# Packed attention output, folded gates and turned maxima in a four-layer transformer kernel

**Profiler page.** The page is one execution under the profiler, slowest core; times in us unless marked ns, Lnnn a source line. Parts: engine busy times, 40 slices in busy tenths (PEclk is TensorE's granted clock), DMA queues, the critical chain, the costliest instruction groups (busy, mean ns, idle before and its releaser), DMA issues.

```text
span 447.9 us, 11645 instructions; the slowest of 8 cores (444.3 to 447.9 us)
## 1 busy us (share of the span) xinstructions
PE 394.6 (88%) x4586; PEld 295.3 (66%) x4586; DVE 299.3 (67%) x904; ACT 275.3 (61%) x533; POOL 109.9 (25%) x127
## 2 busy tenths in 40 slices
PE   3697899999988888999998888899799998796985
PEld 3364665767766465676776665588568888694764
DVE  7379899798365789969743888963874444417741
ACT  1256577679754486686985387697673853624652
POOL 5155400116386480001240220000007020301100
PEclk9999699999999899999999999999999999999999
DMA  7500101325021021312110001210310000000000
GB/s 184 164 1 1 39 13 39 62 34 85 27 62 32 30 91 15 38 35 60 36 36 1 0 1 15 38 26 1 30 20 12 16 1 1 0 1 1 3 1 7
DMA packets 23071, 14.11 MB, mean 31 GB/s; under 512 B 20503, under 2 KB 21669, under 8 KB 23002
## 3 DMA queue, kind: packets, MB, share of 16 engines
q1 hardware_dynamic: 21770, 8.68, 10.3%
q0 software_dynamic: 1248, 4.69, 3.8%
HBM read 8.57 MB, written 0.07 MB: 19 GB/s over the span
## 4 chain that ended last, share of the span: by engine, by line
PE 58%; DVE 24%; ACT 8%; issue 4%; DMA 4%; POOL 2%; ACTq 0%; DVEq 0%; SPq 0%; POOLq 0%
DVE mx L1140 10%; PE ps L785 9%; PE ps L872 8%; PE ps L786 7%; PE ps L856 7%; PE ps L931 6%; PE ps L822 6%; PE ps L762 4%; DMA q_rows<-q_parts 4%; PE ps L944 3%; PE ps L942 3%; PE ps L838 2%; DVE q_parts L1154 2%; DVE mx L1136 2%; DVE q_parts L1155 1%
## 5 line engine op out<-in xcount | busy, mean ns | idle before, releaser
L964 ACT ACTIVATE probs<-ps 128x512 f32<-128x512 f32 x208 | 117.0, 593 | 45.2 <-PE ps L856 40.9
L1140 DVE TENSOR_REDUCE mx<-ps 128x1 f32<-128x512 f32 (+1 forms) x208 | 126.7, 643 | 19.7 <-PE ps L822 18.9
L822 PE MATMUL ps<-k_rows,q_rows 96*128 96x512 bf16 (+1 forms) x208 | 73.2, 376 | 8.8 <-DVE mx L1140 7.0
L1338 POOL TENSOR_TENSOR rstd<-var,half 128x1 f32<-128x1 f32 x29 | 16.1, 556 | 235.9 <-DVE var L1207 198.1
L872 PE MATMUL ps<-probs,v_unit 128*10 128x128 f32 x1664 | 58.9, 276 | 0.3 <-ACT probs L964 0.3
L856 PE MATMUL ps<-q_rows,k_rows 128*128 128x128 bf16 x576 | 50.9, 220 | 4.8 <-DMA q_rows<-q_parts 3.7
L785 PE MATMUL ps<-hT,main 128*128 128x128 f32 (+1 forms) x250 | 51.5, 288 | 2.5 <-ACT hT_tail L986 1.4
L856 PEld LDWEIGHTS ps<-q_rows,k_rows 128*128 128x128 bf16 x576 | 38.6, 98 | 20.6 <-ACT probs L964 6.8
L1343 POOL TENSOR_TENSOR hrstd<-hvar,half 128x16 f32<-128x16 f32 x13 | 38.2, 2936 | 48.9 <-DVE hvar L1272 32.6
L786 PE MATMUL ps<-hT_tail,tail 128*128 128x128 f32 (+1 forms) x250 | 48.2, 275 | 0.0
L872 PEld LDWEIGHTS ps<-probs,v_unit 128*10 128x10 f32 x1664 | 39.2, 92 | 10.7 <-issue 3.5
(11 more groups left out here) (181 smaller groups left out, 633.4 us busy)
## 6 DMA issues: line engine op xcount, KB each, us to landing
main<-in_main SPq DMA_DIRECT2D x2, 720.0 KB, 7.7
main<-in_main POOLq DMA_DIRECT2D x4, 333.5 KB, 3.3
main<-in_main POOLq DMA_DIRECT2D x4, 333.0 KB, 3.7
ada<-in_ada SPq DMA_DIRECT2D x6, 216.0 KB, 4.8
main<-in_main POOLq DMA_DIRECT2D x2, 360.0 KB, 3.8
q_rows<-q_parts SPq DMA_TRANSPOSE x36, 2.5
main<-in_main SPq DMA_DIRECT2D x2, 216.0 KB
main<-in_main POOLq DMA_DIRECT2D x2, 216.0 KB, 3.7
```

Of the source, the lines that this page charges most:

```text
L822: pe.matmul(bank[:, 0:width], q_rows[0:MROW, h, tile_cols(t)], keys[0:MROW, h, 0:width], start=True, stop=True).then_inc(max_psum, 1)
L964: act.activation(flat(probs[:, n % RING]), ps[:, KEYB + bank % 2], ACT.Exp).then_inc(key_read, 1)
L1140: dve.tensor_reduce(mx[:, t, part, step[3]:step[3] + 1], scores[:, 0:width], AX.X, ALU.max).then_inc(max_read, 1)
```

**Starting point.**

| | before |
|---|---|
| median of 3 runs | 452.73 us (451.13 to 452.73) |
| profiled execution: its own time | 450.26 us |
| profiled execution: span of the slowest core | 447.9 us (cores: 444.3 to 447.9) |
| TensorE matmuls busy | 394.6 us, 88% |
| VectorE busy | 299.3 us, 67% |
| ScalarE (ACT) busy | 275.3 us, 61% |
| GpSimd busy | 109.9 us, 25% |
| chain that ended last | PE 58%, DVE 24%, ACT 8%, issue 4%, DMA 4%, POOL 2% |
| DMA transposes of `q_rows<-q_parts` | 36, 2.5 us each from issue to landing |

**Task.**

```python
# layers 0..3; layer 1 uses RMS norms and tanh gates, layers 1 and 3 normalise q and k, layer 2 is a mixture of 4 experts
shift1, scale1, gate1, shift2, scale2, gate2 = split(silu(c) @ W_ada + b_ada, 6)
h = norm(x) * (1 + scale1) + shift1
q, k, v = heads(h @ W_qkv + b_qkv)
o = softmax(q @ k.T * 9 ** -0.5) @ v
x = x + gate1 * (o @ W_proj + b_proj)
h = norm(x) * (1 + scale2) + shift2
x = x + gate2 * (gelu(h @ W_fc1 + b_fc1) @ W_fc2 + b_fc2)     # layer 2: top 2 of 4 experts, weighted
```

**Patch.** Six things change together. Maxima of all tiles are turned by TensorE and copied by ACT. Two groups of four heads share 128 columns of the output bank: a head writes 20 output partitions instead of 10, its values beside ten columns of zeros, and the partner accumulates into the same place, so that out_copy reads 256 columns instead of 512 and two transposes remain of four, while VectorE reads the result in two halves. The gates are multiplied into W_proj and W_fc2 once per layer, by GpSimd, and the gate products and the final add of each tile are dropped. ACT stores the values with two instructions. In layer 3 the queries of tiles 1 to 3 are no longer projected. The scheduler's durations and offsets are new.

```diff
-MAX_BY_TENSOR = {(l, 0) for l in range(LAYERS)}
+MAX_BY_TENSOR = {(l, t) for l in range(LAYERS) for t in range(NT)}
...
 PARTS
-    "out_copy": (("ACT", 0.53),), "turn_out": (("PE", 0.95), ("DVE", 0.5)),
+    "out_copy": (("ACT", 0.29),), "turn_out": (("PE", 0.5), ("DVE", 0.57)),
...
 HEAD_START = {
-    "gate": -4.8, "fc1_last": -8.7, "fc2": 2.4, "pv": -38.1, "oT": -15.6, "max_split": 0.5, "xT": -23.4,
...
+    "gate": -4.8, "pv": -32.9, "max_split": 57.6, "split_k": -12.1, "table": -9.2, "pv_one": -4.6, "head_var":
...
-        v_unit = [sb(f"v_unit{n}", [P, NT, H, HD + 1]) for n in range(2)]
+        v_unit = [sb(f"v_unit{n}", [P, NT, H // PAIR, (PAIR + 1) * (HD + 1)]) for n in range(2)]
-        attn_t = sb("attn_t", [P, NG * P])
+        attn_t = sb("attn_t", [P, NG // PAIR * P])
...
+        def values_of(l, kt, g, i):
+            first_col = g % PAIR * (HD + 1)
+            return v_unit[l % 2][:, kt, g // PAIR * G + i, first_col:first_col + PAIR * (HD + 1)]
...
 PE, pv
-                            last = pe.matmul(ps[OC * i:OC * i + HD + 1, OUTB, g * P:(g + 1) * P],
-                                             v_unit[l % 2][:, kt, g * G + i, :], probs[:, n % RING, i, :],
-                                             start=(kt == kts[0]), stop=(kt == kts[-1]))
+                            last = pe.matmul(ps[OC * i:OC * i + PAIR * (HD + 1), OUTB, tile_cols(g // PAIR)],
+                                             values_of(l, kt, g, i), probs[:, n % RING, i, :],
+                                             start=(kt == kts[0] and g % PAIR == 0),
+                                             stop=(kt == kts[-1] and g % PAIR == PAIR - 1))
 PE, turn_out
-                    for g in range(NG):
+                    for g in range(NG // PAIR):
                         last = pe.transpose(ps[:, DVEB, g * P:(g + 1) * P], attn_t[:, g * P:(g + 1) * P], ident[:])
 PE, qkv (and qkv_tail alike)
-                    pe.matmul(ps[:, WIDE, 0:3 * C], hT[:, 0], w["qkv"], start=True, stop=False)
+                    cols = slice(0 if with_queries(l, step[2]) else C, 3 * C)
+                    pe.matmul(ps[:, WIDE, cols], hT[:, 0], w["qkv"][:, cols], start=True, stop=False)
 ACT, out_copy
-                    act.activation(attn_t[:], ps[:, OUTB], ACT.Copy).then_inc(out_copied, 1)
+                    act.activation(attn_t[:], ps[:, OUTB, 0:NG // PAIR * P], ACT.Copy).then_inc(out_copied, 1)
 DVE, turn_out
-                        link(dve.reciprocal(rsum[:], o[:, :, HD]))
-                        dve.tensor_tensor(o_tile[...], o[:, :, 0:HD], rsum[...], ALU.mult).then_inc(dve_read, 1)
+                        dve.reciprocal(heads_of(sums, 0), o[0][:, :, :, HD:HD + 1])
+                        link(dve.reciprocal(heads_of(sums, 1), o[1][:, :, :, HD:HD + 1]))
+                        dve.tensor_tensor(heads_of(tile, 0), o[0][:, :, :, 0:HD], heads_of(each, 0), ALU.mult)
+                        dve.tensor_tensor(heads_of(tile, 1), o[1][:, :, :, 0:HD], heads_of(each, 1),
+                                          ALU.mult).then_inc(dve_read, 1)
 DVE, proj
-                    from_bank(dve.tensor_tensor(tmp[:], ps[:, DVEB, 0:C], gate[:, l, 0], ALU.mult), *step)
-                    link(dve.tensor_tensor(xa[:], X[:, t], tmp[:], ALU.add))
+                    from_bank(dve.tensor_tensor(xa[:], ps[:, DVEB, 0:C], X[:, t], ALU.add), *step)
 DVE, fc2 (and add dropped)
-                        from_bank(dve.tensor_tensor(tmp[:], o, gate[:, l, 1], ALU.mult), "fc2_a", *step[1:])
+                        dve.tensor_tensor(X[:, step[2]], o, xa[:], ALU.add).then_inc(dve_read, 1)
 POOL
+            def fold_gates(l):
+                pool.wait_ge(w_in[l], 16 * {MOE: 2 * NT, LAST: 2}.get(l, 1))
+                pool.wait_ge(qkv_in[l], 48)
+                pool.wait_ge(act_read, max(use(ACT_BANK, "mods", l, i) for i in range(2)) + 1)
+                w, e = W[l], experts(l)
+                pool.tensor_tensor(w["proj"], w["proj"], gate[:, l, 0], ALU.mult)
+                pool.tensor_tensor(w["proj_tail"], w["proj_tail"], gate[:, l, 0], ALU.mult)
+                deep = w["w2"].rearrange("p e c n -> p (e c) n")
+                signal(pool.tensor_tensor(deep, deep, gate[:, l, 1].unsqueeze(1).broadcast_to([P, e * FC, C]), ALU.mult),
+                       gates_folded, l + 1)
+                if step in (("split_q", 1, NT - 1), ("split_q", MOE, NT - 1)):
+                    fold_gates(l)
+                if step == ("split_q", MOE, NT - 1):
+                    fold_gates(LAST)
```

More of the change, by code:

```diff
@@ L50 @@
 OC = 32
+PAIR = 2
 RING = 8
@@ L139 @@
     "pv": (("PE", 1.21),), "pv_three": (("PE", 0.96),), "pv_two": (("PE", 0.7),), "pv_one": (("PE", 0.45),),
-    "out_copy": (("ACT", 0.53),), "turn_out": (("PE", 0.95), ("DVE", 0.5)),
-    "turn_early": (("PE", 0.95), ("DVE", 0.25)), "turn_late": (("PE", 0.95), ("DVE", 1.2)),
+    "out_copy": (("ACT", 0.29),), "turn_out": (("PE", 0.5), ("DVE", 0.57)),
+    "turn_early": (("PE", 0.5), ("DVE", 0.32)), "turn_late": (("PE", 0.5), ("DVE", 1.27)),
     "share": (("DVE", 0.53), ("ACT", 0.11)), "scale_early": (("DVE", 0.3),),
-    "oT": (("PE", 0.45), ("ACT", 0.35)), "proj": (("PE", 0.56), ("DVE", 0.62)),
+    "oT": (("PE", 0.45), ("ACT", 0.35)), "proj": (("PE", 0.56), ("DVE", 0.22)),
     "logits": (("PE", 0.77), ("DVE", 0.28), ("ACT", 0.2)), "route": (("DVE", 1.83),),
     "fc1_last": (("PE", 0.38), ("ACT", 0.19)), "fc1_a": (("PE", 0.9),), "fc1_b": (("PE", 0.9), ("ACT", 0.51)),
-    "fc2_a": (("PE", 0.78),), "fc2": (("PE", 0.5), ("DVE", 0.26)), "add": (("DVE", 0.26),),
+    "fc2_a": (("PE", 0.78),), "fc2": (("PE", 0.5), ("DVE", 0.26)),
 }
@@ L152 @@
 HEAD_START = {
-    "gate": -4.8, "fc1_last": -8.7, "fc2": 2.4, "pv": -38.1, "oT": -15.6, "max_split": 0.5, "xT": -23.4,
[L154 to L158, removed]
+    "gate": -4.8, "pv": -32.9, "max_split": 57.6, "split_k": -12.1, "table": -9.2, "pv_one": -4.6, "head_var":
+    2.9, "rows_q": 35.1, "fc1_b": 20.7, "exp": 7.7, "scale_early": 40.7, "turn_k": -4.9, "split_q": 5.6, "proj":
+    5.5, "turn_late": 16.0, "turn_out": -26.9, "turn_q": -12.3, "fc1_a": 49.1, "var": 34.3, "pv_three": -36.0,
+    "max": 9.2, "logits": 23.4, "turn_max": 39.3, "qkv": 38.1, "max_rows": -14.9, "xn": 1.2, "head_rstd_q":
+    -3.0, "mods": 33.6, "oT": 24.8, "max_early": -15.9, "share": -0.6, "rows_k": 35.7, "heads_q": -29.9,
+    "fc2_a": -7.4, "out_copy": 9.4,
 }
@@ L257, in chain_post @@
         put(("oT", l, t), last(turning(l, t, LATE)), following("proj", (("proj", l, t), "PE")))
-        w = put(("proj", l, t), last(("oT", l, t)), last(("mods", l, 0)), following("add", last(("add", l, t))))
+        w = put(("proj", l, t), last(("oT", l, t)), following("add", last(("fc2", l, t, experts(l) - 1))))
         w = norm(l, t, 1, w)
@@ L271, in chain_post @@
             last_fc2 = put(("fc2", *s), (("fc2_a", *s), "PE"))
-        return put(("add", l, t), last_fc2, last(("mods", l, 1)))
+        return last_fc2
     for l in range(LAYERS):
@@ L513, in build @@
         xn = sb("xn", [P, 2, C])
-        tmp = sb("tmp", [P, C])
         acc = sb("acc", [P, C])
@@ L597, in build @@
         hid_psum = sem("hid_psum")
-        mlp_psum, x_stored = sem("mlp_psum"), sem("x_stored")
+        mlp_psum, gates_folded = sem("mlp_psum"), sem("gates_folded")
         head_var_ready, hid_last_psum = sem("head_var_ready"), sem("hid_last_psum")
@@ L737, in _ @@
                 sp.dma_start_transpose(rows, parts.rearrange("p h c -> p (h c)")).then_inc(rows_landed[n % LANDS], 16)
-            sp.wait_ge(x_stored, no("add", LAST, 0) + 1)
+            sp.wait_ge(dve_read, use(DVE_BANK, "fc2_a", LAST, 0, 0) + 1)
             sp.dma_start(out, X[:, 0]).then_inc(out_stored, 16)
@@ L863, in _ @@
                     kts = key_tiles(l, t, part)
+                    if no("out_copy", l, t, part) == 0:
+                        pe.wait_ge(pads_written, 2)
                     before = no("out_copy", l, t, part)
@@ L889, in _ @@
                     if step[2] == 0:
-                        pe.wait_ge(w_in[l], 16 * {MOE: 2 * NT, LAST: 2}.get(l, 1))
+                        pe.wait_ge(gates_folded, l + 1)
                         pe.wait_ge(pool_presets, 1)
@@ L941, in _ @@
                     pe.wait_ge(act_read, use(ACT_BANK, "xT", *step[1:], 0) + 1)
-                    pe.matmul(ps[:, WIDE, 0:3 * C], hT[:, 0], w["qkv"], start=True, stop=False)
+                    cols = slice(0 if with_queries(l, step[2]) else C, 3 * C)
+                    pe.matmul(ps[:, WIDE, cols], hT[:, 0], w["qkv"][:, cols], start=True, stop=False)
                 if kind == "qkv_tail":
-                    pe.matmul(ps[:, WIDE, 0:3 * C], hT_tail[:, 0], w["qkv_tail"], start=False, stop=True).then_inc(qkv_psum, 1)
+                    cols = slice(0 if with_queries(l, step[2]) else C, 3 * C)
+                    pe.matmul(ps[:, WIDE, cols], hT_tail[:, 0], w["qkv_tail"][:, cols], start=False,
+                              stop=True).then_inc(qkv_psum, 1)
```

(63 more changed lines are left out.)

**Forecast.** TensorE, 88% busy and 58% of the chain, was taken to bound most of the span. Terms of -5 - 3 + 2 + 1 = -5 us, taken as -6 us with the new order, gave 446.5 us, 8 times in 10 between 438 and 455 us.

**After the run.** The edit cost 1.5% of the run time.

The changed kernel takes 457.95 us (median of 4 runs, 457.24 to 461.24) against 451.93 us before in the same session (4 runs): a ratio of 1.0154, with a 95% interval of 1.0124 to 1.0184. It is slower by 1.5%.

A forecast was written before the change was run, and what follows sets the result against it.

The forecast's parts named there:

- the folds on GpSimd, 25% busy, are hidden: On GpSimd, multiplying the gates into the weights was claimed to fit beside other work and was given no time.
- -5 us for the DMA transposes: DMA transposes, 3.5% of the chain: replacing four pieces saves at most 10 us, about half taken up by queued work.
- -3 for the shorter chain of a tile: Each tile's own chain shortens by 0.7 us, showing only at the last tile of each of four layers.
- +2 for TensorE: TensorE's net gain of 4 us of work, of which half fits into its idle time.
- +1 for ACT: ACT's added copies, 21 us, mostly hidden, with ACT staying near 66% busy.
- -6 in all with a new order: Whole kernel: terms sum to -5 us, and the new order with shorter steps is rather a gain, giving 446.5 us.
- TensorE gains 36 turns of 0.3 us, 11 us: Added maxima transposes on TensorE where it streams densely, before savings on output transposes and layer 3's queries.
- ACT gains 36 x 0.6 = 21 us, mostly hidden: ACT's copies of the added turned maxima, claimed to cost only +1 us of time.
- VectorE stays about level: VectorE's total work was claimed to be about unchanged, with no time added to the sum.
- The new order may add or take a few us: The scheduler's new order: a few us either way, rather a gain with shorter steps, moving -5 to -6 us.
- The way named for the other side: ACT's small-results bank serves 36 more turns, norms and MLP steps queue, time near 457 us; slower had chance 0.15.

**Why the prediction was wrong.**

The kernel became slower, 457.95 against 451.93 us (ratio 1.0154), where 446.5 us and a gain were forecast. The main cause is that the gate products of the weights on GpSimd hold VectorE up: with them left out (the gates then not applied), and the order of every engine unchanged, the kernel took 447.2 us, 10.7 us less than the changed kernel and 5.1 us less than the kernel before, which took 452.35 us beside it.

The step that failed is "the folds on GpSimd, 25% busy, are hidden": the multiplications of the gates into the weights were put at nothing. The step asked only whether GpSimd had time, which it has, and not what ran on VectorE beside them. The trace of the changed kernel shows what was missing. A multiplication of 2,880 elements per partition runs on GpSimd for 6.25 us, and a VectorE sum of 16 elements with two inputs in SBUF, begun 1.0 us later, lasts 5.28 us and ends 0.04 us after it, where the same instruction took 183 ns (median) before. Three multiplications of 1.7 us held conversions of four elements for 2.49 us (with two short ones of GpSimd ahead of it), 1.49 and 1.48 us. Together that is 10.0 us above the usual, all on the chain, because each of these instructions is a link between a maximum and the transposition that TensorE waits for. Behind the longest, TensorE's granted clock was 0.83 over 30 us, and 1.00 in the kernel without folds. The Trainium skill, page "SBUF — State Buffer", section "SBUF: two separate sides", names such a hold: there VectorE and GpSimd share a pair of SBUF ports by an exclusive lock. The ends above agree with it; the conversion of 2.49 us, which lasted through three GpSimd instructions, goes beyond it.

The trace of the kernel before already had a small case. Start us, length us, first GpSimd, then VectorE:

```profile
46.49 2.50 POOL L1361 MEMSET tail<- 128x2884 f32 x1
```

```profile
47.83 1.19 DVE L1154 CAST q_parts<-mx 128x4 bf16<-128x4 f32 x1
```

The clearing of a weight's tail on GpSimd ended at 48.99 us, and a conversion whose median is 0.18 us ended at 49.02.

The converse and the length of the instructions were tried as well. The kernel before with multiplications of the same sizes added on GpSimd took 466.6 instead of 452.35 us; a conversion was held in it for 6.10 us, and with two shorter holds that is 8.7 of the 14.3 us. The changed kernel with its long multiplications cut into pieces of 144 elements, about 0.5 us each, took 451.6 us with all of the computation, 6.3 us less than with the long ones, though GpSimd was busy for 4.5 us more. Nor do the folded weights come late: no instruction of the changed kernel's trace waited for one of the long multiplications.

Point by point, for the rest:

- The sum: -5 us for the DMA transposes, -3 for the shorter chain of a tile, +2 for TensorE, +1 for ACT, and -6 in all with a new order. All that isn't the fold came out at -5.1 us (447.2 against 452.35), near the forecast of -6, but no term of it was measured by itself, so the nearness may be luck. The DMA share of the chain did go from 3.5% to nothing.
- TensorE gains 36 turns of 0.3 us, 11 us. The term was sized too low: the rows of before give 12.9 us for 32 turns, 0.40 us each. The turned maxima cost 27.9 us of matmul time for 272 transposes against 12.9 for 128, so 15.0 us, and 13.6 us in the kernel without folds. The halved output transposes gave back 10.5 - 6.7 = 3.8 us. In all, TensorE's busy time is 395.5 us without folds against 394.6.
- ACT gains 36 x 0.6 = 21 us, mostly hidden. It went from 275.3 to 300.8 us, 25.5 us. The copies account for 21.5 us (36 x 596 ns); the new order has 38 loads of function tables instead of 30, 8 x 1.283 = 10.3 us, the smaller output copies give 3.5 us back, and the rest, 3 us less, is spread. The kernel without folds has all of it, 300.8 us, and is faster than the kernel before, so it cost less than the rest of the change gained; more isn't shown.
- VectorE stays about level. 296.0 us without folds against 299.3; 306.2 with them.
- The new order may add or take a few us. It carries far more. The changed kernel with the offsets of before took 487.5 us, 29.5 us more. The maxima turned by TensorE alone, under the offsets of the kernel before, cost 23.2 us (475.5 against 452.35); maxima by DMA under the new offsets cost 20.1 us (467.3 against 447.2, both without folds). So the parts don't add up one by one, and what the turned maxima are worth when the order is fitted to either choice stays open.
- The way named for the other side was that 36 more turns queue at the PSUM bank of ACT's small results, for 457 us. It met the number and not the cause: the kernel without folds has the same 36 turns through that bank, in the same order, and takes 447.2 us.

**What to carry to other kernels.**

Work moved to GpSimd isn't free because GpSimd is idle: look at which VectorE instructions will run beside it, above all small ones between two steps of the main chain that read and write SBUF only, and count the length of each long GpSimd instruction that passes over many elements, not GpSimd's total. If it has to be there, cut it into short instructions, as here, or put it where VectorE reads PSUM or has slack, which wasn't tried. Look in the trace you have for a VectorE instruction that lasts several times its median: what held it is shown beside it. Where a static scheduler with fitted offsets makes the order, a part of a change tried alone under the other's offsets measures the order as well: here 20 us and more for parts whose own terms were 5 us.

**What the runs showed of the hardware.**

- A VectorE instruction of 0.18 us lasted 6.10 us beside one GpSimd multiplication of 6.26 us, and ended 0.03 us after it. A maximum that VectorE reads from PSUM was not held: 0.69 us beside the same kind of multiplication. A GpSimd memset of 2,884 elements, 2.50 us, held a conversion for 1.19 us.
- GpSimd's powers of 16 elements, 2.9 us each, held nothing: 95 VectorE instructions ran beside them in the changed kernel, none more than 0.02 us above the median of its kind.
- Beside pieces of 0.5 us, issued back to back, held instructions mostly lasted about 0.4 us; on four of eight cores one, though, was held through seven instructions in a row, for 3.05 us.
- A stall of TensorE's matmuls of 5.76 us was followed by a granted clock of 0.83 over the 30 us behind it; second products in the chain then took 0.43 us for four instead of 0.22.
